# Graph attention and mixture of experts: table setup and node stage as one unrolled stage, query table without zeros

**Profile.** One profiled execution on the slowest core, in us unless ns is written; L12 is line 12 of the kernel. 1 busy time (PEld: TensorE's weight loads), 2 busy tenths in 40 slices (PEclk: granted clock), 3 DMA queues, 4 the chain that ended last, 5 costly groups with the idle time before them and its releaser, 6 DMA issues. The chain is left out here.

```text
span 2512.8 us, 81476 instructions
## 1 busy us (share of the span) xinstructions
PE 2027.7 (81%) x23367; PEld 1654.0 (66%) x23368; DVE 1544.6 (61%) x4706; ACT 1287.4 (51%) x5596; POOL 1474.9 (59%) x1413
## 2 busy tenths in 40 slices
PE   1886677777777777777777776754999999999997
PEld 0554556565555656565555655643999999999997
DVE  4343688888888888888888877851333333333332
ACT  0554466666666666666666667851333333333332
POOL 2332777777777777777777750672444444454453
PEclk9999899999999999999999998966999999999999
DMA  5776888888888888888888889935222222222221
GB/s 177 239 252 228 272 274 274 271 274 272 272 274 272 274 272 273 272 273 273 273 273 272 273 242 253 202 76 166 40 36 38 39 36 37 39 36 37 39 36 26
DMA packets 425763, 468.51 MB, mean 186 GB/s; under 512 B 103350, under 2 KB 344118, under 8 KB 425556
## 3 DMA queue, kind: packets, MB, share of 16 engines
q0 software_dynamic: 102208, 286.18, 39.2%
q1 hardware_dynamic: 315604, 168.89, 24.3%
q10 hardware_dynamic: 7872, 12.58, 1.4%
HBM read 399.48 MB, written 67.99 MB: 186 GB/s over the span
## 5 line engine op out<-in xcount | busy, mean ns | idle before, releaser
L649 POOL DMA_INDIRECT g_we<-kvtab,g_idx x980 | 938.0, 957 | 316.0 <-issue 298.4
L1535 ACT ACTIVATE experts_hT<-experts_ph,experts_gb 128x128 f32<-128x128 f32 x840 | 239.9, 369 | 501.1 <-PE experts_ph L1560 501.0
L1449 POOL DMA_INDIRECT out<-experts_y,experts_to x105 | 250.7, 2388 | 368.5 <-DVE experts_y L1495 346.8
L1560 PE MATMUL experts_ph<-experts_xT,experts_w1t 128*128 128x128 f32 x3360 | 395.9, 276 | 0.0
L1560 PEld LDWEIGHTS experts_ph<-experts_xT,experts_w1t 128*128 128x128 f32 x3360 | 387.3, 193 | 0.1
L1571 PE MATMUL experts_py<-g_we,experts_hT 128*128 x1680 | 380.2, 379 | 1.6 <-ACT experts_hT L1535 0.8
L720 ACT ACTIVATE g_we<-edges_ppT 128x512 f32<-128x512 f32 x245 | 146.2, 597 | 435.8 <-PE edges_ppT L821 435.8
L786 PE MATMUL edges_prel<-g_we,g_relp 64*128 64x256 bf16 x1470 | 124.4, 274 | 285.3 <-DVE g_we L663 275.9
L728 ACT ACTIVATE g_we<-edges_psc,edges_nm 128x128 f32<-128x128 f32 x980 | 345.2, 370 | 7.0 <-DVE edges_nm L672 7.0
L1571 PEld LDWEIGHTS experts_py<-g_we,experts_hT 128*128 128x128 f32 x1680 | 311.2, 190 | 40.1 <-issue 2.2
L700 DVE TENSOR_TENSOR g_we<-edges_pk,g_we 128x512 f32<-128x512 f32 x490 | 315.7, 686 | 24.9 <-PE edges_pk L799 11.9
(11 more groups left out here) (186 smaller groups left out, 2820.4 us busy)
## 6 DMA issues: line engine op xcount, KB each, us to landing
g_we<-qtab SPq DMA_DIRECT2D x980, 64.0 KB
edges_dt<-dts SPq DMA_DIRECT2D x245, 64.0 KB
g_we<-kvtab,g_idx POOLq DMA_INDIRECT x980
xx<-g_we SPq DMA_DIRECT2D x49, 256.0 KB, 2.2
kvtab<-g_we SPq DMA_DIRECT2D x49, 256.0 KB, 2.6
qtab<-g_we SPq DMA_DIRECT2D x49, 256.0 KB, 2.8
g_we<-W ACTq DMA_DIRECT2D x12, 1024.0 KB, 13.7
g_we<-xx SPq DMA_DIRECT2D x12, 1024.0 KB, 8.8
```

The costliest lines, as they stand in the source:

```text
L649: pool.indirect_dma_start(out=kv[n % 8][:, i, :], out_offset=None, in_=a["kvtab"], in_offset=bass.IndirectOffsetOnAxis(ap=g.idx[:, 4 * n + ...
L1449: pool.indirect_dma_start(out=a["out"], out_offset=bass.IndirectOffsetOnAxis(ap=to[t.slot][:, 0:1], axis=0), in_=y[t.slot][:], in_offset=N ...
L1535: last = act.activation(hT[b][:, m, :], ph[b][j][:, m % 4, :], ACT.Gelu, bias=gb[t.slot % 4][:, 2 * KD + m:2 * KD + m + 1])
L1560: last = nc.tensor.matmul(ph[b][j][:, m % 4, :], w1t[b][:, c * H + m * P:c * H + (m + 1) * P], xT[b][:, c, :], start=(c == 0), stop=(c == ...
```

**Starting point.**

| what | value |
|---|---|
| time, median of 3 runs | 2518.89 us (2516.46 to 2521.77) |
| profiled execution, its own time | 2515.55 us |
| its span in the profile | 2512.8 us |
| TensorE matmul busy | 2027.7 us, 81% |
| VectorE busy | 1544.6 us, 61% |
| ScalarE busy | 1287.4 us, 51% |
| GpSimd busy | 1474.9 us, 59% |
| HBM read / written | 399.48 MB / 67.99 MB |
| gathers of key/value rows, 980 of them | 938.0 us busy on GpSimd, 957 ns each |
| packets under 512 B | 103,350 |

**Computes.**

```python
h = LN(x)                                   # 6250 x 256
enh = h + 0.1 * query_emb
Q, K, V = (enh @ W + b for W, b in ...)     # 4 heads of 64
mod_k = K[src] + 0.2 * rel_w[edge_type]     # per edge
scores = (Q[dst] * mod_k).sum(-1) / 8       # per edge and head
w = segment_softmax(scores, dst)
agg = segment_sum(w * V[src], dst)          # V itself where a node has no edge
x = x + LN(agg @ Wo + bo + h) * gamma + beta
t = LN(x)
p = softmax(t @ Wr + br); best two of 8 experts, weights normalised
x = x + sum over the two of weight * (gelu(LN_e(t) @ W1_e + b1_e) @ W2_e + b2_e)
```

**Change tried.**

- Setup is no stage of its own any more. Its loads, its table operations on VectorE, its eight fetches of edge records on GpSimd and the stores of its tables are laid between the 49 tiles of nodes, two slots for table operations per turn on VectorE. The stage is fully unrolled, and its tables live in the buffer of the sums instead of the weight buffer.
- TensorE does the products of tile t-4 before the transposes of tile t-2; VectorE normalises t-2 and adds the constants to t-5. x has eight buffers instead of four, and the first four tiles of x are loaded from ScalarE's queue.
- The query table holds, per window, 128 partitions of 64 floats instead of 128 with zeros in half of them. In nodes ScalarE writes it with two operations of 128 partitions in place of four of 64; in edges a step's scores are four products (64 rows of contraction, 32 columns of weights) in place of two (128 rows, 64 columns).
- The weights of the first two experts load at the start of the edges and no longer in setup.
- The experts' GpSimd loop has a drain after each tile.

```diff
-QREC = P
+QREC = D // P * WIN
...
+    first, firstw = (part_of(g, i * P * SPC, [ET - 1], I32, g.fin) for i in two)
+    key, keyj = (part_of(g, (2 + i) * P * SPC, [ET - 1], F32, g.fin) for i in two)
...
+    xin = [part_of(g, SHARED + i * D, [D]) for i in eight]
+    x1s = [part_of(g, SHARED + (8 + i) * D, [D]) for i in four]
+    xT = [part_of(g, SHARED + (12 + i) * D, [KD, P]) for i in four]
+    kv = [part_of(g, SHARED + (16 + 2 * i) * D, [ROW]) for i in four]
+    xo = [part_of(g, SHARED + (24 + 2 * i) * D, [2, D]) for i in four]
+    qo = [part_of(g, SHARED + (32 + i) * D, [WPT, KD, WIN]) for i in four]
...
+            sp.dma_start(first, spread(a["first"])).then_inc(first_in, 16)
+            sp.dma_start(g.wkv[:, :, 0:D], a["Wk"].rearrange("(c p) n -> p c n", p=P)).then_inc(w_in, 16)
+            sp.dma_start(g.wkv[:, :, D:2 * D], a["Wv"].rearrange("(c p) n -> p c n", p=P)).then_inc(w_in, 16)
+            sp.dma_start(g.wq, a["Wq"].rearrange("(c p) n -> p c n", p=P)).then_inc(w_in, 16)
+            sp.dma_start(bkv[:, 0:D], spread(a["bk"])).then_inc(b_in, 16)
+            sp.dma_start(bkv[:, D:2 * D], spread(a["bv"])).then_inc(b_in, 16)
+            sp.dma_start(bqc[:], a["bq"]).then_inc(b_in, 16)
+            sp.dma_start(g.bo, spread(a["bo"])).then_inc(bo_in, 16)
...
+            for t in range(TURNS):
+                n = t + 4
+                if 4 <= n < NT:
+                    wait(sp, xo_ok, n - 7)
+                    load_x(sp, n)
+                if t == 4:
+                    sp.wait_ge(spare_ok, 2)
+                    sp.dma_start(a["slots"].rearrange("(p r) c -> p (r c)", r=512), spare[:].rearrange("p r c -> p (r c)")).then_inc(spare_out, 16)
+                if t == 5:
+                    sp.wait_ge(zero_ok, 1)
+                    sp.dma_start(rows(a["xn"], NPAD, P), zero[:]).then_inc(spare_out, 16)
+                if t == 10:
+                    sp.wait_ge(wi_ok, 1)
+                    sp.dma_start(a["wtab"].rearrange("(p c) -> p c", p=P), wi[:]).then_inc(wtab_out, 16)
+                if t == 12:
+                    sp.wait_ge(wtab_out, 16)
+                    sp.dma_start(wrow, spread(a["wtab"][0:SQ])).then_inc(row_in, 16)
+                    sp.dma_start(g.wreg[0:1, :], a["wtab"].rearrange("(o n) -> o n", o=1)).then_inc(reg_in, 16)
+                if 0 <= t - 3 < NT:
+                    store_xo(t - 3)
+                if 0 <= t - 6 < NT:
+                    store_kv(t - 6)
+                    store_q(t - 6)
+                if 0 <= t - DTS_AT < SPRAY:
+                    store_dt(t - DTS_AT)
+            sp.wait_ge(late_in, 64)
+            sp.wait_ge(reg_in, 16)
             sp.wait_ge(dt_out, 16 * SPRAY)
-            sp.wait_ge(tables_in, 32)
+            sp.wait_ge(spare_out, 32)
...
+            for n in range(NT):
+                b = n % 4
+                pool.wait_ge(x1_ok, n + 1)
+                wait(pool, xo_out[b], 16 * (n // 4))
+                pool.tensor_tensor(xo[b][:, 0, :], x1s[b], g.bo, ALU.add).then_inc(x1b_ok, 1)
+                pool.tensor_tensor(xo[b][:, 1, :], xin[n % 8], g.beta, ALU.add).then_inc(xo_ok, 1)
+                if 7 <= n < 7 + SPC:
+                    c = n - 7
+                    pool.wait_ge(ji_ok, 1)
+                    pool.indirect_dma_start(out=rec[:, c, :], out_offset=None, in_=a["edges"],
+                                            in_offset=bass.IndirectOffsetOnAxis(ap=ji[:, c:c + 1], axis=0)).then_inc(recs_in, 16)
...
+            def count(c):
+                tick(v.tensor_scalar(hit[:, 0:ET - 1], key, sno[:, c:c + 1], 0.0, ALU.is_le, ALU.add, accum_out=jf[:, c:c + 1]))
...
+            def tables(t, k):
+
+                if (t, k) == (0, 0):
+                    v.wait_ge(first_in, 16)
+                    tick(v.tensor_single_scalar(firstw, first, 5, ALU.arith_shift_right))
+                elif (t, k) == (0, 1):
+                    ready()
+                    v.wait_ge(consts_ok, 2)
+                    tick(v.tensor_tensor(key, firstw, keyj, ALU.add))
+                elif t in (1, 2, 4, 5):
+                    ready()
+                    count(2 * (1, 2, 4, 5).index(t) + k)
...
+                elif (t, k) == (20, 0):
+                    v.wait_ge(recs_in, 16 * SPC)
+                    v.tensor_copy(srcf, rec[:, :, 0:P]).then_inc(src_ok, 1)
+                elif (t, k) == (20, 1):
+                    v.wait_ge(wi_ok, 1)
+                    tick(v.tensor_scalar(w32[:], wi[:], float(WIN), -1.0, ALU.mult, ALU.add))
+                elif 21 <= t <= 24:
+                    ready()
+                    near_of(2 * (t - 21) + k)
+                elif t in (25, 26):
...
+            for t in range(TURNS):
+                if t < NT:
+                    stats_of(t)
+                if 0 <= t - 2 < NT:
+                    rs_of(t - 2)
+                if t < NT:
+                    tables(t, 0)
+                    mv_of(t)
+                if 0 <= t - 2 < NT:
+                    x1_of(t - 2)
+                tables(t, 1)
+                if 0 <= t - 5 < NT:
+                    keep(t - 5)
 
...
-                for h in range(HEADS):
-                    c, half = h // 2, slice(h % 2 * HD, (h % 2 + 1) * HD)
-                    last = act.activation(qo[b][half, :, c, h % 2, :], pq[p][half, c, :].rearrange("p (w n) -> p w n", n=WIN),
-                                          ACT.Identity, bias=g.ncq[half, c:c + 1], scale=-SCALE)
...
+            def q_of(n):
+                act.wait_ge(pq_ok, n + 1)
+                wait(act, qo_out[n % 4], 16 * (n // 4))
+                for c in range(KD):
+                    last = act.activation(qo[n % 4][:, :, c, :], pq[n % 2][:, c, :].rearrange("p (w n) -> p w n", n=WIN),
+                                          ACT.Identity, bias=g.ncq[:, c:c + 1], scale=-SCALE)
+                last.then_inc(qo_ok, 1)
...
+            act.dma_start(qcol[:], a["q_emb"]).then_inc(q_in, 16)
+            for n in four:
+                load_x(act, n)
+            act.wait_ge(g.c_ok, 1)
+            for t in range(TURNS):
+                if t == 3:
+                    act.wait_ge(g.c_ok, 3)
+                if 0 <= t - 1 < NT:
+                    sd_of(t - 1)
+                if 0 <= t - 5 < NT:
+                    q_of(t - 5)
+                if 0 <= t - 3 < NT:
+                    xT_of(t - 3)
...
+            def products(n):
+                b, p = n % 4, n % 2
+                pe.wait_ge(xT_ok, n + 1)
+                wait(pe, kv_ok, n - 1)
+                for k in range(KD):
+                    last = nc.tensor.matmul(pkv[p], xT[b][:, k, :], g.wkv[:, k, :], start=(k == 0), stop=(k == KD - 1))
+                last.then_inc(pkv_ok, 1)
+                wait(pe, qo_ok, n - 1)
+                for m in two:
+                    for k in range(KD):
+                        last = nc.tensor.matmul(pq[p][:, m, :], g.wq[:, k, m * P:(m + 1) * P], xT[b][:, k, :],
+                                                start=(k == 0), stop=(k == KD - 1))
+                last.then_inc(pq_ok, 1)
+
...
+            for t in range(2, TURNS):
+                if t == 5:
+                    pe.wait_ge(g.c_ok, 3)
+                if 0 <= t - 4 < NT:
+                    products(t - 4)
+                if 0 <= t - 2 < NT:
+                    turn_x(t - 2)
+                if t == 24:
+                    pe.wait_ge(src_ok, 1)
+                    for c in range(SPC):
+                        last = nc.tensor.transpose(pidx[c // 4][:, c % 4, :], srcf[:, c, :], g.ident[:])
+                        if c % 4 == 3:
+                            last.then_inc(pidx_ok, 1)
...
-            def body(t):
-                products(t - 2)
-                turn_x(t - 1)
-            walk(pe, 1, NT + 1, body, head=2, tail=2)
...
+            for e in range(EARLY):
+                load_w(act, a, g, e)
...
+                pe.sem_inc(pe_seen, 1)
                 for i in four:
-                    for c in range(KD):
-                        last = nc.tensor.matmul(psc[p][c * HD:(c + 1) * HD, i, :], q[b][:, i, c * HD:(c + 1) * HD], kT[p][:, i, c, :],
-                                                start=False, stop=True, tile_position=(0, c * HD), skip_group_check=True)
+                    for h in range(HEADS):
+                        c, at = h // 2, slice(h % 2 * HD, (h % 2 + 1) * HD)
+                        last = nc.tensor.matmul(psc[p][h * WIN:(h + 1) * WIN, i, :], q[b][at, i, c * WIN:(c + 1) * WIN], kT[p][at, i, c, :],
+                                                start=False, stop=True, tile_position=(h % 2 * HD, h * WIN), skip_group_check=True)
...
                 gather(t + 4)
                 add(t)
+                pool.drain()
             walk(pool, 0, MT - 5, body, period=YS)
...
-                    with Scope(nc, "setup") as s:
-                        setup(nc, a, g, s)
                     with Scope(nc, "nodes") as s:
```

More of the change, by code:

```diff
@@ L65 @@
 SPARE = EARLY * WREC
+DTS_AT = 30
 SLOT = 4 * ROW
```

(164 more changed lines are left out.)

316 lines of the change are left out of this document (109 added, 207 removed).

**Estimate beforehand.** TensorE's tiles were to pace nodes and GpSimd's gathers the edges. Edges starting near 195 instead of 250 us remove 55 us, the experts' weights cost 3: 2518.9 - 55 + 3 = 2467 us, range 2450 to 2492.

**Outcome.** The kernel now needs 3.1% less time.

The kernel after took 2440.82 us (median of 4 runs, 2439.1 to 2443.24), the kernel before, run beside it, 2517.68 us (median of 4, 2514.86 to 2521.77). The ratio is 0.9694, 95% interval 0.9677 to 0.9711: faster by 76.9 us, where 52 were forecast, and outside the forecast range.

What follows compares the result with a forecast made beforehand.

Steps and rivals of the forecast that it cites:

- the first product would start near 20 us: Start of nodes: weights and first x tiles land, constants are multiplied, then the first product near 20 us (an estimate).
- the table work fits into VectorE's idle time: Nodes: table operations take some 25 us of VectorE, which has 94 us idle from 70 to 230 us.
- bandwidth freed in the edges buys nothing: Edges: GpSimd issues a gather each 1.26 us, so bandwidth freed by half-sized queries gains nothing.
- the score products of 64 rows by 32 columns still overlap: Edges: four score products instead of two add perhaps 0 to 0.6 us of TensorE per quad, over 1.09.
- the way to a slower kernel, 3.4 us a quad: Edges, strongest opposite case: quarter-tile score products do not overlap, kernel some 2760 us; slower given chance 0.05.
- the experts' drain costs nothing: Experts: the drain added there is off the path; no time was put for it.
- The wait for ScalarE's copy: Nodes: TensorE's largest idle group, 25.6 us, waits for the transposed x; products issued two tiles later should find it there.
- 3.3 us a tile: Nodes: a tile falls from 3.62 us, of which TensorE is busy 3.10, to 3.3 us, over 49 tiles.
- the drain and the barrier, for which an estimate had stood: End of nodes: 8 us of drain, stage ends near 190 us, edges start near 195 instead of 250.
- the edges keep their pace: Edges: GpSimd goes on issuing a gather each 1.26 us.
- 3 for this load: Start of the edges: two experts' weights (4 MB) load where transfers are already dense, 3 us lost.
- GpSimd waits for no other engine: Edges: read from the idle rows of the kernel before, as ground for gathers at 1.26 us each.

**Why the prediction was right or wrong.**

**What moved the time.** Two things of about equal size, each shown alone. The first is the lag: a tile's products now come one tile later on TensorE, with the products and the transposes of another tile between a tile's transposes and its own products, so that TensorE no longer waits for ScalarE's copy of the transposed x. That gave 38.4 us when it was done alone in the kernel before (2478.34 against 2516.77 us), and cost 37.2 us when it alone was undone in the kernel after (2478.01 against 2440.82). The second is laying setup's table work between the tiles: with the tables made first again the kernel took 2476.54 us, 35.7 more, and the first gather started 32.9 us later. These three kernels ran once each; the runs of the kernel before spread over 10.6 us (2511.14 to 2521.77), under a third of either effect.

Two smaller gains stand beside them that no run separates: even with the tables first, the first product starts 17.0 us earlier than in the kernel before (44.7 against 61.7), and the first gather follows the last product after 6.4 instead of 12.8 us. Against all this the edges take 19.1 us more. With the zeros of the query table put back the kernel took 2444.2 us in its one run, 3.4 more, which is within the spread: the first gather came 6.7 us later and the gathers' stretch was 7.2 us shorter. Unrolling and the eight x buffers show nothing in the product span: the lag alone, in loops, brought it from 176.2 to 139.1 us, and the whole change to 139.5.

**What was right.** That the change is faster, by the lag and the overlap; that the first product would start near 20 us (16.6); that the table work fits into VectorE's idle time (the product span with the tables between the tiles is 139.5 us, without them 144.3); that bandwidth freed in the edges buys nothing (with the zeros put back 273 GB/s moved instead of 245, and a gather came each 1.261 us instead of 1.273); that the score products of 64 rows by 32 columns still overlap. These took 1.08 us a quad, the wider ones before 1.09, so the way to a slower kernel, 3.4 us a quad, was not there; that price had no row behind it, and such a product fills an eighth of the array, not a quarter as the forecast called it. That the experts' drain costs nothing fits the time after the last gather, 1022.2 us and before 1026.3, but no run took the drain out alone. The wait for ScalarE's copy was named rightly too, although the change puts one tile more between transposes and products, and not two: before, the products of tile t-2 came ahead of the transposes of tile t-1, and now those of t-4 come ahead of those of t-2.

**The step that failed: 3.3 us a tile.** The forecast took TensorE's busy time, 3.10 us a tile, for its work, and added a little: 49 tiles of 3.3 us. Measured were 2.91 over the whole product span (139.5 / 48) and 2.80 from 50 to 70 us, where TensorE was never idle. Busy time that is broken by a wait holds more than work. The timeline of TensorE before:

```profile
151.61 1.05 PE L565 MATMUL nodes_pq<-g_we 128*128 128x128 f32 x8
152.50 0.38 PE L551 MATMUL nodes_pT<-g_ident,g_we 128*128 128x128 f32 x2
153.36 1.98 PE L560 MATMUL nodes_pkv<-g_we 128*128 128x512 f32 x4 [0.47 <-ACT g_we L523]
155.18 1.05 PE L565 MATMUL nodes_pq<-g_we 128*128 128x128 f32 x8
```

and after:

```profile
143.51 0.38 PE L564 MATMUL nodes_pT<-g_ident,g_we 128*128 128x128 f32 x2
143.73 1.88 PE L572 MATMUL nodes_pkv<-g_we 128*128 128x512 f32 x4
145.45 1.05 PE L577 MATMUL nodes_pq<-g_we 128*128 128x128 f32 x8
146.34 0.38 PE L564 MATMUL nodes_pT<-g_ident,g_we 128*128 128x128 f32 x2
146.56 1.88 PE L572 MATMUL nodes_pkv<-g_we 128*128 128x512 f32 x4
```

From the start of the transposes to the next value product it was 0.86 us (152.50 to 153.36) and is 0.22 (143.51 to 143.73). Of the 0.64 us saved only 0.47 was shown as idle: the transposes are drawn 0.38 us long in both, but after the products start 0.22 us into them. Another 0.10 us is the products' own: 1.82 us to the query products before (153.36 to 155.18), 1.72 after. Together 0.74 us, from 3.57 to 2.83 us between two tiles. In its section "Step-by-step: what each phase is for" the page "TensorE: Matmul & The Clock Gate" of the Trainium skill says that the end of one matmul in the array overlaps the start of the next, and that an isolated one cannot hide it. By that rule a stream that is never broken costs less than its parts, and the trace agrees: the same 14 instructions took 2.83 us in an unbroken stream, and 3.57 us with one wait of 0.47 us in it.

In the ledger: the forecast had the first product at 20 us, the last 48 x 3.3 = 158.4 us later and the first gather 16.6 us after that, at 195. Measured: 16.6, 139.5 and 6.4, at 162.5. So 3.4 us came from the start, 18.9 from the tile and 10.2 from the drain and the barrier, for which an estimate had stood. The tile is the largest term: with 18.9 us more the kernel would have taken some 2460 us, within the forecast range.

**The step that missed the other way: "the edges keep their pace", less 3 us.** They took 19.1 us more. At their start GpSimd waited 11.2 us for a free buffer, 0.3 before, while the 4 MB of experts' weights load there and the transfer engines are full (share 1.06, 375 GB/s from 170 to 180 us). With the weights loaded during the tiles instead, that wait fell to 0.9 us and the gathers' stretch became 8.5 us shorter, where the forecast had put 3 for this load. The rest is pace, 1.273 us a gather instead of 1.261, about 12 us over 980. Once in each quad of four steps VectorE makes the one-hots, a 0/1 table, in 0.49 us. From 400 to 1300 us 155 of 707 gathers started with more than 0.15 us of them still to come, and took 0.97 to 1.14 us instead of 0.95. With the one-hots put ahead of VectorE's maxima the kernel took 2417.02 us, 23.8 less; 12.7 us of that is the shorter mean gather, and the wait at the start of the edges was 7.8 us shorter as well. The forecast read from idle time that "GpSimd waits for no other engine", which was so in the kernel before, where no gather of that stretch took over 0.974 us. What it left out is that a gather can be held inside its own duration, which shows in no wait: before, 131 of 714 gathers also started during the one-hots, but never with more than 0.15 us of them to come.

**What to carry to other kernels.**

Where TensorE waits once a turn for a copy of what it has just produced, put one more turn between the two before anything else: here a few changed lines gave 38.4 us alone, and all the rest of the change 37.5 us on top (2478.34 to 2440.82). Judge what that can give by the distance between starts in a part of the trace that runs without a break, not by idle time alone. And when an engine paces a stage, look at the spread of its durations, not only at its waits, and look again after a change: another engine's instruction that runs at the wrong moment can lengthen them, and a change elsewhere can move it there.

**What the runs showed of the hardware that had not been expected.**

A gather on GpSimd is longer when it starts while VectorE runs the one-hots (one instruction a quad, 128x512, int8 to bf16, 486 ns). From the timelines of the kernel after between 400 and 1300 us, by how much of the one-hots was still to come when the gather started:

| still to come, us | gathers | mean duration, us |
|---|---|---|
| no one-hots running | 537 | 0.948 |
| up to 0.10 | 10 | 0.946 |
| 0.10 to 0.15 | 5 | 0.954 |
| 0.15 to 0.20 | 77 | 0.989 |
| 0.20 to 0.25 | 31 | 1.054 |
| 0.25 to 0.30 | 36 | 1.097 |
| over 0.30 | 11 | 1.124 |

Beyond about 0.14 us each further part of the one-hots is added to the gather, as if it needed something 0.14 us after its start and got it when VectorE was done. That has a limit, which the kernel with the one-hots ahead of the maxima shows: ten gathers that started with 0.31 to 0.39 us to come took 1.13 to 1.21 us, but seven that started with 0.45 to 0.47 us to come, right behind the start of the one-hots, took 0.94 to 0.95 and were not held. The kernel before shows no gather over 0.974 us in the same stretch: there the one-hots never had more than 0.15 us to go when a gather started. With the zeros put back into the query table 107 of 164 overlaps had at most 0.15 us to come, and 714 gathers fitted again; this points to the rhythm, and not the work, as what the lighter score products changed in the edges, but no run shows it alone. The undisturbed duration itself is 0.947 us in some kernels (the kernel after, and the one with the zeros put back) and 0.957 in others (the kernel before, and the one with the tables made first); no run here says why.

The page "SBUF — State Buffer" of the Trainium skill says in its section "Who interferes with whom" that VectorE and GpSimd share a pair of ports, that a tensor_scalar in a two-port mode takes it, and that the other engine then blocks until it is free. The growth of the duration with the overlap agrees; that it is this port was not tried, as no run here made the one-hots in another way.

The four products of 64x32 run as fast as the two of 128x64 that they replace: 5664 matmul records in 190.7 us, against 2852 in 195.2 us with the zeros put back, over the same 900 us. For a quad that is 1.08 and 1.09 us.
